# One fused transformer layer on one core: normalise two batches ahead, a key tile put first in its step, the keys' token-0 constant added by DVE

## What was changed

DVE normalises the rows of batch b + 2 at the end of step 6 of batch b, and no longer those of batch b + 1 at the head of step 0. In step 3, the key tile `k0` stands in front of the relative-key tiles `a0` and `a1`. The constant of key token 0 was added by an extra matmul of two columns in each head pair's key projection (two in each key tile, 48 in all); now DVE adds it to column 0 of the pair with two small operations in each key tile (a `tensor_scalar` that writes the high part, a `scalar_tensor_tensor` for the low part, a wait of DVE on itself between them), ACT copies and DVE subtracts the other 255 columns, and a [128, 1] tile holds the constant. At the start, the tiles of the key constant are no longer cleared, filled and split by DVE, two small loads come in their place, and TensorE waits for the value constant at the first `v` tile and not at the first `k` tile.

```diff
@@ -57,7 +57,7 @@
     tail(2, ("c0", 2))
     front(2, ("q", 2))
     tail(3, ("r1", 0))
-    front(3, ("a", 0), ("a", 1), ("k", 0))
+    front(3, ("k", 0), ("a", 0), ("a", 1))
     tail(4, ("r1", 1), ("r1", 2))
     front(4, ("a", 2))
     tail(5, ("r1", 3))
@@ -123,6 +123,7 @@
 
 
 TURN, WEIGH = 2, 3
+NORMALISE = 6
 
 
 def of_row(t, g):
@@ -207,7 +208,8 @@
         key_lo = sb("key_lo", [128, A_COLS + B_COLS], F32R)
         key_hot_sb = sb("key_hot_sb", [128, S], F32R)
         in_low = sb("in_low", [128, 1])
-        key_t0 = sb("key_t0", [128, 128], F32R)
+        key_t0_sb = sb("key_t0_sb", [128, 2])
+        key_t0s = sb("key_t0s", [128, 1])
         val_t0 = sb("val_t0", [128, HALF * DH], F32R)
         at_0 = sb("at_0", [128, 128], F32R)
         b1_sb = sb("b1_sb", [128, HID // 128])
@@ -234,8 +236,8 @@
             key_hot_raw = sb_early("key_hot_raw", [128, S])
             etab_sb = sb_early("etab_sb", [VOCAB, D])
             pe_sb = sb_early("pe_sb", [128, TC, D])
-            t0_sb = sb_early("t0_sb", [1, 2, 2, DH])
-            t0_sum = sb_early("t0_sum", [1, 2, DH])
+            val_t0_sb = sb_early("val_t0_sb", [1, 2, DH])
+            val_t0s = sb_early("val_t0s", [1, DH])
         raw = [raw_sb[:, c * CHUNK:c * CHUNK + CHUNK] for c in range(6)]
 
         with ExitStack() as late:
@@ -419,7 +422,8 @@
                     half = slice(e * width // 2, (e + 1) * width // 2)
                     sp.dma_start(key_raw[r, c0:c0 + cols].rearrange("p (g f) -> p g f", f=width)[:, :, half],
                                  src).then_inc(ld_rel, 16)
-            sp.dma_start(t0_sb[:], t0_in.rearrange("(o t) a d -> o t a d", o=1)).then_inc(ld_t0, 16)
+                sp.dma_start(key_t0_sb[r, :], key_t0).then_inc(ld_t0, 16)
+            sp.dma_start(val_t0_sb[:], val_t0_in.rearrange("(o a) d -> o a d", o=1)).then_inc(ld_t0, 16)
             for n in range(4):
                 sp.dma_start(key_hot_raw[REL * n:REL * n + REL, :], key_hot).then_inc(ld_hot, 16)
             sp.dma_start(hot_sb, val_hot.rearrange("(t p) f -> p t f", p=128)).then_inc(ld_hot_v, 16)
@@ -593,14 +597,21 @@
                 hi, lo = (q_hi[p], q_lo[p]) if kind == "q" else (k_hi, k_lo)
                 whole = G[:, :].rearrange("p (r s) -> p r s", r=2)
                 if on_act:
-                    copy(hi[:, pairs, :], whole, SCALE if kind == "q" else 1.0).then_inc(moved_hi[kind], 1)
+                    if kind == "q":
+                        copy(hi[:, pairs, :], whole, SCALE).then_inc(moved_hi["q"], 1)
+                    else:
+                        copy(hi[:, pairs, 1:S], whole[:, :, 1:S]).then_inc(moved_hi["k"], 1)
                     return
                 eng.wait_ge(moved_hi[kind], b.at(TILES[kind], j + 1))
                 if kind == "q":
                     ins = eng.scalar_tensor_tensor(out=lo[:, pairs, :], in0=whole, scalar=SCALE,
                                                    in1=hi[:, pairs, :].bitcast(F32), op0=ALU.mult, op1=ALU.subtract)
                 else:
-                    ins = high_low(eng, lo[:, pairs, :], whole, hi[:, pairs, :])
+                    eng.tensor_scalar(hi[:, pairs, 0], whole[:, :, 0], key_t0s[:, 0:1], None, ALU.add).then_inc(t0_added, 1)
+                    high_low(eng, lo[:, pairs, 1:S], whole[:, :, 1:S], hi[:, pairs, 1:S])
+                    eng.wait_ge(t0_added, b.at(TILES["k"], j + 1))
+                    ins = eng.scalar_tensor_tensor(out=lo[:, pairs, 0], in0=whole[:, :, 0], scalar=key_t0s[:, 0:1],
+                                                   in1=hi[:, pairs, 0].bitcast(F32), op0=ALU.add, op1=ALU.subtract)
             elif kind == "x":
                 split_x(eng, on_act, b, G, moved_hi["x"], b.at(1, 1))
                 if on_act:
@@ -871,8 +882,6 @@
                 for tl in steps[:b.ahead]:
                     side(tl)
                 for s, tl in enumerate(steps):
-                    if s == 0 and b.exists(1) and b.exists(-1):
-                        normalise(b.after(1), filled["x"], hn_ready)
                     if s % 2 == 0:
                         maxima(b, s)
                         maxima(b, s + 1)
@@ -884,22 +893,23 @@
                     behind(b, s, WEIGH, move_wt)
                     if s >= b.ahead:
                         side(tl)
+                    if s == NORMALISE and b.exists(2):
+                        normalise(b.after(2), filled["x"], hn_ready)
 
             for step, tl in enumerate(first_front):
                 if step == 1:
-                    dve.wait_ge(ld_t0, 16)
-                    dve.tensor_tensor(t0_sum[:], t0_sb[:, :, 0, :], t0_sb[:, :, 1, :], ALU.add).then_inc(t0_ready, 1)
-                    dve.wait_ge(t0_ready, 1)
-                    dve.wait_ge(t0_cleared, 3)
-                    each = (key_t0[:].rearrange("p (e d) -> p e d", d=DH), val_t0[:].rearrange("p (e d) -> p e d", d=DH))
-                    for n, t0 in enumerate(each):
-                        dve.tensor_copy(t0[0:1], t0_sum[:, n:n + 1, :].to_broadcast([1, t0.shape[1], DH])).then_inc(t0_high, 1)
+                    dve.wait_ge(ld_t0, 16 * 3)
+                    dve.tensor_tensor(key_t0s[:], key_t0_sb[:, 0:1], key_t0_sb[:, 1:2], ALU.add).then_inc(t0_ready, 1)
+                    dve.tensor_tensor(val_t0s[:], val_t0_sb[:, 0, :], val_t0_sb[:, 1, :], ALU.add).then_inc(t0_ready, 1)
+                    dve.wait_ge(t0_ready, 2)
+                    dve.wait_ge(t0_cleared, 2)
+                    of_heads = val_t0[:].rearrange("p (h d) -> p h d", d=DH)
+                    every = val_t0s[:].unsqueeze(1).to_broadcast([1, HALF, DH])
+                    dve.tensor_copy(of_heads[0:1], every).then_inc(t0_high, 1)
                     dve.tensor_copy(at_0[0:1, 0:1], ones[0:1, 0:1]).then_inc(t0_high, 1)
                     dve.tensor_copy(at_0[REL:REL + 1, 0:1], ones[REL:REL + 1, 0:1]).then_inc(t0_high, 1)
-                    dve.wait_ge(t0_high, 4)
-                    for n, t0 in enumerate(each):
-                        high_low(dve, t0[REL:REL + 1], t0_sum[:, n:n + 1, :].to_broadcast([1, t0.shape[1], DH]),
-                                 t0[0:1]).then_inc(t0_ready, 1)
+                    dve.wait_ge(t0_high, 3)
+                    high_low(dve, of_heads[REL:REL + 1], every, of_heads[0:1]).then_inc(t0_ready, 1)
                 side(tl)
                 for c in embeddings_behind.get(step, ()):
                     embed(c)
@@ -1080,15 +1090,13 @@
                         pe_.wait_ge(moved["x"], b.at(1, 1))
                     if static_first(b) and j == 0:
                         pe_.wait_ge(raw_lo, 2 if kind == "q" else 4)
-                        if kind == "k":
-                            pe_.wait_ge(t0_ready, 3)
                     for r in range(2):
                         n0 = (0 if kind == "q" else H * DH) + (2 * j + r) * 128
-                        more = [(G[:, r * S:r * S + 2], key_t0[:], at_0[:, 0:2])] if kind == "k" else ()
-                        ins = project(G[:, r * S:r * S + S], False, slice(0, S), w_qkv, slice(n0, n0 + 128), more)
+                        ins = project(G[:, r * S:r * S + S], False, slice(0, S), w_qkv, slice(n0, n0 + 128))
                 elif kind == "v":
                     if static_first(b) and j == 0:
                         pe_.wait_ge(raw_lo, 6)
+                        pe_.wait_ge(t0_ready, 3)
                     n0 = 2 * H * DH + (j % 2) * 6 * DH
                     t0 = (j // 2) * 128
                     more = [(G[:, 0:6 * DH], at_0[:], val_t0[:])] if t0 == 0 else ()
```

More of the change, by code:

```diff
@@ L175, in high_low, with build @@
     return eng.tensor_tensor(low, whole, high.bitcast(F32), ALU.subtract)
-def build(nc, tok, etab, pe, qkw, proj_w, proj_b, key_a, key_b, val_rel, t0_in, key_hot, val_hot,
+def build(nc, tok, etab, pe, qkw, proj_w, proj_b, key_a, key_b, key_t0, val_rel, val_t0_in, key_hot, val_hot,
           ident_in, w1_in, b1_in, w2_in, out):
@@ L312, in build @@
         t0_high = sem("t0_high")
+        t0_added = sem("t0_added")
         front_dma = sem("front_dma")
@@ L778, in _ @@
             dve.memset(ones[:], 1.0).then_inc(low_set, 1)
-            for t in (key_t0, val_t0, at_0):
+            for t in (val_t0, at_0):
                 dve.memset(t[:].bitcast(F32), 0.0).then_inc(t0_cleared, 1)
@@ L1273 @@
         "key_b": np.concatenate([key_rel[ROWS:NGRP, :SIDE], key_rel[NGRP + 1:, :SIDE]]).transpose(2, 0, 1),
+        "key_t0": np.stack([a["tab_kv"][0], a["tab_kh"][0]], axis=1),
         "val_rel": val_rel.transpose(1, 0, 2).reshape(REL, -1),
-        "t0": np.stack([np.stack([a["tab_kv"][0], a["tab_kh"][0]]), np.stack([a["tab_vv"][0], a["tab_vh"][0]])]),
+        "val_t0": np.stack([a["tab_vv"][0], a["tab_vh"][0]]),
         "key_hot": hot[order].T,
```

## What the kernel has to compute

```python
h = emb(x) * sqrt(192) + pe                       # [8, 256, 192]
n = layernorm(h)
q, k, v = split(n @ qkv_w.T)                      # 12 heads of 64
attn = (q @ k.T + einsum(q, r_p_k)) * 64 ** -0.5  # r_p_k[i, j] = tab_kv[iv[i, j]] + tab_kh[ih[i, j]]
attn = softmax(attn)                              # iv = ih = 0 where i or j is token 0
o = attn @ v + einsum(attn, r_p_v)                # r_p_v likewise, from tab_vv and tab_vh
h = h + o @ proj_w.T + proj_b
h = h + gelu(layernorm(h) @ in_w.T + in_bias) @ out_w
```

## The kernel as it stood

| | before |
|---|---|
| median of 3 runs | 578.39 us |
| lowest, highest | 576.25, 582.48 us |
| profiled execution, its own time | 578.48 us |
| span of its trace | 576.7 us |
| mean granted TensorE clock | 0.938 |
| busy share PE, PEld, DVE, ACT, POOL | 89%, 85%, 65%, 59%, 32% |

### Its profile

The page is one execution under the profiler, slowest core; times in us unless marked ns, Lnnn a source line. Parts: engine busy times, 40 slices in busy tenths (PEclk is TensorE's granted clock), DMA queues, the critical chain, the costliest instruction groups (busy, mean ns, idle before and its releaser), DMA issues.

```text
span 576.7 us, 11915 instructions
## 1 busy us (share of the span) xinstructions
PE 515.5 (89%) x4496; PEld 490.4 (85%) x4496; DVE 373.9 (65%) x910; ACT 340.7 (59%) x926; POOL 185.0 (32%) x177
## 2 busy tenths in 40 slices
PE   4795998799989998999899989998999878889997
PEld 3794998699979997999789978997899768779996
DVE  5854447776777677767776776687668888752220
ACT  4354577477647764776467646764676676634331
POOL 4804424512451245123512351236123563100000
PEclk9889799799979997999799979997999899889999
DMA  8624021003000300030003000200021200000001
GB/s 219 102 29 123 2 35 22 2 2 50 7 2 2 50 8 2 2 48 8 2 2 44 13 2 1 43 15 1 1 37 21 96 2 1 1 1 28 24 19 41
DMA packets 14002, 15.98 MB, mean 28 GB/s; under 512 B 7421, under 2 KB 11716, under 8 KB 13732
## 3 DMA queue, kind: packets, MB, share of 16 engines
q1 hardware_dynamic: 13802, 15.17, 13.7%
q10 hardware_dynamic: 144, 0.07, 0.0%
HBM read 7.36 MB, written 2.36 MB: 17 GB/s over the span
## 4 chain that ended last, share of the span: by engine, by line
PE 64%; DVE 13%; ACT 10%; issue 6%; SPq 4%; POOL 2%; DMA 1%; DVEq 0%; POOLq 0%
PE bank L1002 20%; PE bank L1057 9%; PE bank L1021 7%; PE bank L1031 6%; PE bank L1130 6%; PE bank L1189 5%; ACT P L677 5%; DVE OT L643 4%; PE bank L1051 3%; PE bank L1044 2%; PE bank L1046 2%; PE bank L1045 2%; DVE hn L814 2%; SPq L420 2%; DVE negmax L839 1%
## 5 line engine op out<-in xcount | busy, mean ns | idle before, releaser
L524 POOL TENSOR_TENSOR P<-P,rden 128x512 f32<-128x512 f32 x96 | 98.9, 1042 | 272.6 <-DVE rden L844 272.5
L686 ACT ACTIVATE PT_hi<-bank 128x512 fp32r<-128x512 f32 x96 | 57.3, 597 | 79.5 <-PE bank L1031 79.1
L677 ACT ACTIVATE P<-bank,negmax 128x256 f32<-128x256 f32 x192 | 89.1, 471 | 20.4 <-DVE negmax L839 19.2
L643 DVE TENSOR_TENSOR OT<-bank,OT 64x225 f32<-64x225 f32 (+2 forms) x224 | 84.6, 378 | 5.0 <-PE bank L1051 0.4
L1031 PE MATMUL bank<-ident,P 128*128 128x128 f32 x384 | 65.0, 295 | 17.7 <-DVE PT_lo L175 15.2
L175 DVE TENSOR_TENSOR PT_lo<-bank,PT_hi 128x512 fp32r<-128x512 f32 x96 | 65.5, 682 | 20.9 <-ACT PT_hi L686 19.8
L839 DVE TENSOR_REDUCE negmax<-bank 128x2 f32<-128x512 f32 x96 | 61.6, 683 | 13.6 <-PE bank L1021 13.1
L1002 PE MATMUL bank<-x_hi,wa_hi 128*128 128x256 f32 x192 | 60.4, 325 | 8.7 <-DVE x_lo L175 5.3
L1031 PEld LDWEIGHTS bank<-ident,P 128*128 128x128 f32 x384 | 44.4, 148 | 27.7 <-issue 16.4
L1057 PE MATMUL bank<-q_hi,key_hi 128*34 128x90 f32 (+3 forms) x272 | 60.9, 249 | 5.3 <-DVE q_lo L600 5.3
L1044 PE MATMUL bank<-PT_hi,V_hi 128*128 128x256 f32 x192 | 64.1, 334 | 1.0 <-DVE WT L175 0.5
(11 more groups left out here) (112 smaller groups left out, 1284.2 us busy)
## 6 DMA issues: line engine op xcount, KB each, us to landing
rel_whole<-rel_stage SPq DMA_DIRECT2D x32, 96.0 KB, 3.5
rel_whole<-rel_stage SPq DMA_DIRECT2D x32, 90.0 KB, 2.9
out<-OT SPq DMA_DIRECT2D x8, 192.0 KB, 2.0
raw_sb<-in_qkw SPq DMA_DIRECT2D x3, 384.0 KB, 7.9
raw_sb<-in_qkw SPq DMA_DIRECT2D x6, 192.0 KB, 7.9
val_raw<-in_val_rel SPq DMA_DIRECT2D x3, 264.0 KB, 5.8
pw_sb<-in_proj_w SPq DMA_DIRECT2D x1, 576.0 KB, 4.5
rel_whole<-in_w SPq DMA_DIRECT2D x1, 576.0 KB, 4.2
```

The source lines that it names most:

```text
L524: pool.tensor_tensor(P[h % 3][:], P[h % 3][:], rden[:, h % 4, :].unsqueeze(2).to_broadcast([128, TC, S]), ALU.mult).then_inc(probs_scaled, 1)
L643: ins = eng.tensor_tensor(dst, src, dst, ALU.add)
L677: ins = act.activation(P[h % 3][:, t, :], score_bank[h % 2][:, t * S:t * S + S], ACT.Exp, bias=negmax[:, h % 4, t:t + 1], accum_out=den[:, ...
```

## Expected

TensorE, busy 89% of the span, was taken to bound the kernel. Savings of 10 us (normalisation), 5 (key tile), 5 (two-column matmuls) and 2 (start), less 3 for DVE's additions, gave 19 us: 560 us, range 551 to 571.

## Measured

The kernel now needs 4.2% less time.

| | before | after |
|---|---|---|
| median | 577.97 us (4 runs) | 554.38 us (4 runs) |
| lowest, highest | 576.25, 582.48 us | 552.87, 556.53 us |
| ratio, 95% interval | | 0.9583 [0.9519, 0.9647] |
| profiled execution: its own span | 576.7 us | 551.1 us |
| mean granted TensorE clock | 0.938 | 0.966 |

A forecast was written before the change was run, and what follows sets the result against it.

The forecast's parts named there:

- DVE in front of the maxima: Start of a batch: with rows normalised long before, maxima and all behind start about 1.6 us sooner, six batches: 10 us.
- The clock: Behind the waits at a batch's start: if its fall to half goes, up to 2 us more a batch; little counted on.
- The key tile in front: Step 3: TensorE has 1.2 us of work while DVE finishes the queries' low part; six waits go, 5 us.
- The key constant: Key tiles: without the two-column matmul, 0.11 us saved 48 times, 5 us; new DVE operations mostly hide, 3 us taken off.
- The start: Kernel start: the 3.4 us wait for the value constant leaves the first key tile, DVE's low parts remain: 2 us.

## Looking back

### Why the prediction was right in the time and wrong in two terms

The prediction was 560 us, 19 us less, and the kernel takes 554.38, 23.6 us less.

**Main cause.** Moving DVE's normalisation of rows from the head of a batch to its middle gives 18.3 of the 23.6 us: with this move alone the kernel took 559.27 us against 577.58. Half of that is DVE's work gone from in front of the row maxima: from the first scores of a batch to the first query projection the time fell by 1.55 to 1.96 us in each of six batches, 9.7 us in all. The other half is TensorE's clock, which no longer falls to 1.2 GHz under the query projections that follow: they took 4.09 us in one batch before and 2.53 us with the move, and over the six batches this gives 9.1 us.

**DVE in front of the maxima, 10 us predicted: right.** The rows were ready long before TensorE wanted them, the stretch from the first scores to the query projection went from 9.12 to 7.56 us, and the work hides in step 6. There it is even shorter: the two operations took 0.67 us in one go, where they had taken 1.63 us at the head of the batch.

**The clock, up to 2 us a batch named and "I count on little of it": the step that failed.** The prediction reasoned that about 2.3 us of idle time stay around the exponentials and that the clock would therefore mostly still fall. The idle time did stay (0.94 and 1.23 us after), yet the clock stayed at 2.4 GHz in four of the six batches. The size of the effect was shown apart from DVE's order: with useless matmuls in TensorE's two waits and nothing else changed, the kernel before went to 571.00 us, 7.0 us less, and its projections took 2.55 us. A lower clock was worth nothing while TensorE waited for DVE and ACT: with only the first wait filled, the fall came later, and the kernel stayed at 577.17 us. The windows here rest on two levels, 0.50 and 1.00 (values between them are stretches with some of each), and the falls come behind waits. The Trainium skill, in "TensorE: Matmul & The Clock Gate", Part 1, says that the clock is held at half rate until activity releases it, and that there are only two rates; the trace agrees.

**The key tile in front, 5 us predicted: too small.** The six waits for the queries' low part (5.3 us) went, as predicted, but a batch at a full clock is 1.0 us shorter (54.8 to 53.8 us without the change to the key constant) or 1.2 us (54.4 to 53.2 with it), some 6 to 7 us in the six batches that had the wait. Where the 0.1 to 0.3 us above the wait itself come from was not traced. Taking this part back from the whole change cost 8.9 us, some of it in falls of the clock.

**The key constant, 5 us less 3 for DVE, so 2 us: about right, not settled by the times.** It is worth 0.4 to 0.6 us a batch at a full clock (54.8 to 54.4, 53.8 to 53.2), some 2.5 to 3.5 us in six batches. DVE was 4.6 us busier than with the constant still added by matmuls (375.2 against 370.6 us), 0.2 us for each of 24 key tiles, where the estimate had been 0.3.

**The start, 2 us predicted: not settled.** The wait of 3.4 us at the first key tile went, but TensorE then waited 1.5 us for the queries' low part and 2.9 us for the keys'. DVE came to the queries' low part no sooner (at 24.94 us, before at 24.30): one copy on a single partition, in the shorter list of the start, took 2.65 us. The scores of batch 0 began at 50.9 to 51.3 us in the three kernels with the new start, one profiled execution each, and at 51.6 to 54.6 in the five with the old one, so it may be worth anything from 0.3 to 3.7 us.

**The sum.** In batches 1 to 6, from the first scores of batch 1 to those of batch 7, the profiled execution before took 348.7 us and the one after 323.7, 25.1 us less. The terms are 9.7 and 9.1 us for the normalisation, 6 to 7 for the key tile and some 3 for the constant, 28 to 29 us. Against them stand the two falls that this execution still shows: batch 1 took 56.25 us and batch 6, where the fall was short, 54.60, against 53.20 for each of the other four, 4.4 us in all. That leaves about 24 us. Outside these batches the gains and losses nearly cancel: the start and batch 0 are 2.4 us shorter, batch 7 up to its last scores 0.6 us, and the end, from these scores on, is 2.6 us longer (96.1 against 93.5 us) at a granted clock of 0.95 where it was 0.96. By the medians the change saves 23.6 us. So the forecast came out 5.6 us too high mainly by the clock, 9.1 us less the 4.4 that the remaining falls cost, where the prediction had next to nothing. Had the clock stayed up in all six batches, the miss would have been some 4 us larger, and nothing in the prediction decides how many of them it does.

### What to carry to other kernels

Look at the clock line beside the waits. A wait of 1 us at a busy engine can cost twice, once as idle time and once as a slow stretch behind it, and the second half is only worth something where that engine, and not another, has the work. Useless matmuls in the waits of TensorE tell these two apart with a few lines. And work of another engine that is needed much later belongs where nobody waits behind it; parts of a change that are each good on their own can come with a fall of the clock, as here in every kernel that added one to the moved normalisation, so they are judged by batches with and without one.

### What the runs showed of the hardware

The clock does not follow the waits of one batch alone. In the kernel after, these two rows are from a batch in which it did not fall,

```profile
157.91 0.63 PE L1041 MATMUL bank<-ident,P 128*128 128x128 f32 x4 [0.94 <-DVE PT_lo L176]
161.11 0.36 PE L1012 MATMUL bank<-x_hi,wa_hi 128*128 128x256 f32 x1 [1.23 <-DVE x_lo L176]
```

and these from one in which it did, with the same waits and the same time between them; the longer projection matmul (0.55 against 0.36 us) is the half clock:

```profile
370.70 0.63 PE L1041 MATMUL bank<-ident,P 128*128 128x128 f32 x4 [0.94 <-DVE PT_lo L176]
373.91 0.55 PE L1012 MATMUL bank<-x_hi,wa_hi 128*128 128x256 f32 x1 [1.23 <-DVE x_lo L176]
```

What tips it was not found: kernels with nearly equal waits had none of these falls in batches 1 to 6 (the normalisation alone, in its profiled execution) or two (with any other part added). All four runs with the normalisation alone had a mean granted clock of 0.972, and the four of the whole change 0.957 to 0.966.

DVE's normalisation was slow beside GpSimd (POOL). At the head of the batch GpSimd had operations of its own running all the while, and the two DVE operations took 1.63 us; in step 6 GpSimd did nothing, and they took 0.67 us. GpSimd at the head of a batch before, then DVE in step 6 after:

```profile
217.99 1.04 POOL L524 TENSOR_TENSOR P<-P,rden 128x512 f32<-128x512 f32 x1
...
218.99 1.05 POOL L501 TENSOR_TENSOR rel<-rel_whole,in_low 128x512 fp32r<-128x512 f32 x1
```

```profile
238.40 0.67 DVE L825 TENSOR_SCALAR hn<-h_sb,mv,rstd 128x192 f32<-128x192 f32 x2
```

The Trainium skill, in "SBUF — State Buffer", under "Who interferes with whom", has the vector engine and GpSimd share one pair of ports, as an exclusive lock. The rows agree with that, 0.38 us for one such operation alone and 0.86 us in the median beside GpSimd; no run here took GpSimd's work away to show it. With the normalisation alone moved, DVE's busy time fell from 373.9 to 368.5 us, though it does the same operations.
